# Value matmuls of both key tiles of a head group issued together in an attention stage on one Trainium2 core

## The chip, the cores and the metric

The kernel runs on one NeuronCore of a Trainium2 chip. The metric is the device time of one execution in microseconds (us). TensorE (PE) multiplies and transposes, PEld is its loading of weights, VectorE is DVE, ScalarE is ACT, GpSimd is POOL, SyncE (SP) issues the transfers. Each engine works through its own queue in order and meets the others at semaphores.

## What is computed

Ten stages over x of shape (8, 256, 256): a feed-forward stage, a softmax attention (projection, attention, output), a feed-forward stage again, a gated replacement from a table, a retention (projection, retention, output), and the gate again. The change touches the softmax attention alone:

```python
def _L0_attn_ref(x, w_qkv, w_proj):      # 8 batches, 256 tokens, 16 heads of 16
    qkv = (x @ w_qkv).reshape(Bc, Lc, 3, H, HD)
    q, k, v = (qkv[:, :, 0], qkv[:, :, 1], qkv[:, :, 2])
    q = rope(jnp.transpose(q, (0, 2, 1, 3)), Lc)
    k = rope(jnp.transpose(k, (0, 2, 1, 3)), Lc)
    v = jnp.transpose(v, (0, 2, 1, 3))
    att = jnp.einsum('bhqd,bhkd->bhqk', q, k) * scale
    att = jax.nn.softmax(att, axis=-1)
    out = jnp.einsum('bhqk,bhkd->bhqd', att, v)
    out = jnp.transpose(out, (0, 2, 1, 3)).reshape(Bc, Lc, Dc)
    return out @ w_proj
```

## The kernel before, in words

The attention stage (`attend`, from L651 for TensorE) is unrolled over steps b = 0 to 8, one batch a step, with the rests of batch b - 1 in step b. The orders on the engines are written out by hand.

**Two passes of scores.** The softmax needs the maximum of each row before the exponential. So scores are computed twice. The *first scores* (`first_half`, L533) have queries on the partitions; VectorE takes their row maxima (`maxima`, L1319). A first score f (16 to a batch, f = 0 to 15) is two matmuls into bank f % 2 of PSUM, so there are two banks in turn; `wait(pe, max_done, b * 16 + (f - 1))` lets f begin when the maxima up to f - 2 are out. The *turned scores* (L666) have keys on the partitions, and `less_max` (L673) subtracts the maxima, turned beforehand, by a matmul into the same bank. ScalarE then takes the exponential of four heads at once into `probs` (`exps`, L972).

**Units.** A step has eight units, u = 0 to 7. Unit u makes the turned scores of head group q = u // 2 and key tile j = u % 2, and with them two first scores of a later batch, here called the low one and the high one by their place: in step b, units 0 to 5 do f = 4 to 15 of batch b + 1, units 6 and 7 do f = 0 to 3 of batch b + 2. TensorE's order in a unit is low(0), turned score, low(1), less_max, turned score, high(0), less_max, high(1), two turned scores, two less_max, where 0 and 1 are the two matmuls of a first score; the row halves of the array work two by two. The unit also waits for the exponential of unit u - 2, whose bank it takes. "Pair" means units (0,1), (2,3), (4,5) or (6,7).

**Values.** `values(b, p, q, 0, tiles)` (L613 to L639) multiplies the exponentials of head group q by the values, four matmuls of 32 columns of the array per key tile j, each shown as two instructions, summed over j = 0, 1 in bank 6 + q % 2. At j = 0 it waits for the bank: for q = 1 and 2 that its last reader, VectorE's division of the batch before, is done (`normed`), for q = 3 that the turned maxima have been copied (`mT_ready`). At each j it waits for the exponential. The last one adds to `pv_done`, and ScalarE copies the result (`keep_heads`, L957). In what follows V is one block of values, V(q,j).

**Order before.** Unit 0, V(3,0) of batch b - 1; unit 1, V(3,1) of batch b - 1; unit 2, V(0,0); unit 3, V(0,1), turning of heads 0 of b - 1 (`turn_heads`, L612, into bank 7); unit 4, V(1,0); unit 5, V(1,1), turning of heads 1 (into bank 6); unit 6, V(2,0), `turn_max` for b + 1 (L658); unit 7, V(2,1).

**VectorE's order** in a step (L1396 and around): maxima f = 4 to 11 of b + 1, division of heads 0 of b - 1 (`divide`, L1394 and L1396), maxima 12 to 15, the parts of the maxima (`max_parts`, L1381 to L1387), division of heads 1, maxima 0 to 3 of b + 2.

Of the kernel before, what the change touches and what calls it, by code (L numbers as in the profile page):

```python
# [110 lines left out]
def macaron_kernel(nc, a, out, schedule=SCHEDULE):  # L111
    ctx = ExitStack()
    with ctx:
# [125 lines left out]
        def bank(i, *shape):  # L239
            v = ps[:, i, :]  # L240
            if not shape:
                return v
            names = "abcd"[:len(shape)]
            return v.rearrange(f"p ({' '.join(names)}) -> p {' '.join(names)}",
                               **{c: s for c, s in zip(names, shape)})
# [40 lines left out]
        def wait(eng, s, value):  # L286

            if not (isinstance(value, int) and value <= 0):
                eng.wait_ge(s, value + (START if s in from_one else 0))
# [32 lines left out]
        def stack_landed(eng, r, b):  # L322

            eng.wait_ge(stacked[b % ROPE_BUFS], 16 * STACK_DMAS * (r * (NB // ROPE_BUFS) + b // ROPE_BUFS + 1))
# [124 lines left out]
        def _(pe):  # L449
# [165 lines left out]
            def values(b, p, q, r, tile_of=range(TT)):  # L615

                n = b + r * NB
                for j in tile_of:
                    if j == 0:
                        pe.wait_ge(vaug_ready, n + 1)  # L620
                        if r == 1:
                            wait(pe, o_kept, n * QUADS + q)
                        elif q < 3:
                            wait(pe, o_kept, b * QUADS + (q - 1))
                            if b > 0 and q > 0:
                                wait(pe, normed, b * 2 + (q - 2))
                        else:
                            pe.wait_ge(mT_ready, min(b + 2, NB))
                    if r == 0:
                        pe.wait_ge(exp_done, b * 8 + (2 * q + j + 1))  # L630
                    to = bank(6 + (q % 2 if r == 0 else 0))
                    for g in range(4):
                        h = 8 * (g // 2) + 2 * q + g % 2 if r == 0 else 4 * q + g
                        cols = slice(0, T) if r == 0 or j == 0 else slice(P, T)
                        rhs = probs[:, q % 2, j, g, 0:(T if r == 0 or j == 0 else P)]
                        m = nc.tensor.matmul(to[32 * g:32 * g + 32, cols], vaug[:, p, j, h, :], rhs,  # L636
                                             start=(j == 0), stop=(j == TT - 1), tile_position=(0, 32 * g))
                    if j == TT - 1:
                        m.then_inc(pv_done, 1)  # L639
# [11 lines left out]
            def attend():  # L651
                def turn_max(b, p):
                    pe.wait_ge(m_ready, b + 1)

                    wait(pe, mT_ready, b)
                    wait(pe, o_kept, b * QUADS - 2)
                    for j in range(TT):
                        m = nc.tensor.transpose(bank(7).bitcast(BF16)[:, j * P:(j + 1) * P],  # L658
                                                mparts[:, p, j].rearrange("q c a h -> q (c a h)"), identb[:])
                    m.then_inc(m_turned, 1)  # L660

                def turned_score(b, q, j, g):

                    e, s = g // 2, g % 2
                    rows = slice(64 * e, 64 * e + 64)
                    nc.tensor.matmul(bank(2 + 2 * j + e, 2, T)[:, s, :], stack[rows, b, 2 * q + s, 1, j * P:(j + 1) * P],  # L666
                                     stack[rows, b, 2 * q + s, 0, :], start=True, stop=False)

                def less_max(p, q, j, g):

                    e, s = g // 2, g % 2
                    rows = slice(64 * e, 64 * e + 64)
                    return nc.tensor.matmul(bank(2 + 2 * j + e, 2, T)[:, s, :], minus[rows, 8 * e + 2 * q + s, :], mT[rows, p, :],  # L673
                                            start=False, stop=True)

                pe.wait_ge(in_const, 16 * 2)
                wait(pe, max_done, 2 * PAIRS)
                turn_max(0, 0)
                stack_landed(pe, 0, 1)
                for f in range(4):  # L680
                    for i in range(2):
                        first_half(1, f, i, 0)

                def step(b, p):

                    ahead = iter([(1, f) for f in range(4, 2 * PAIRS)] + [(2, f) for f in range(4)])

                    def first():
                        on, f = next(ahead)
                        if b + on >= NB:  # L690
                            return lambda i: None
                        if f == 0:
                            stack_landed(pe, 0, b + on)
                        return lambda i: first_half(b + on, f, i, 0)

                    def unit(u):
                        q, j = u // 2, u % 2
                        low_first, high_first = first(), first()
                        low_first(0)
                        wait(pe, exp_done, b * 8 + (u - 1))  # L700
                        turned_score(b, q, j, 2)
                        low_first(1)
                        if u == 0:
                            pe.wait_ge(mT_ready, b + 1)
                        less_max(p, q, j, 2)
                        turned_score(b, q, j, 0)
                        high_first(0)
                        less_max(p, q, j, 0)
                        high_first(1)
                        turned_score(b, q, j, 1)  # L710
                        turned_score(b, q, j, 3)
                        less_max(p, q, j, 1)
                        less_max(p, q, j, 3).then_inc(st_done, 1)

                    for u in range(8):
                        if present(b):
                            unit(u)
                            if u >= 2:
                                values(b, p, (u - 2) // 2, 0, (u % 2,))
                        if preceding(b):  # L720
                            if u < 2:
                                values(b - 1, 1 - p, 3, 0, (u,))
                            elif u in (3, 5):
                                turn_heads(b - 1, 1 - p, 0, (u - 3) // 2)
                        if u == 1 and not present(b):
                            turn_out(0, 0, 0)
                        if u == 6 and following(b):
                            turn_max(b + 1, 1 - p)
                unrolled(step)

            def retain():
# [1115 lines left out]
```

## Time and profile before

| | before |
|---|---|
| time, median of 3 runs (lowest, highest) | 618.81 us (617.51, 619.35) |
| the profiled execution's own time | 618.28 us |
| its span | 616.5 us |
| busy: PE, PEld, DVE | 527.3, 383.8, 477.1 us |
| busy: ACT, POOL | 335.2, 234.2 us |
| granted clock of TensorE, mean | 0.972 |
| values of both attention-like stages, L636, 1024 instructions | 69.1 us |
| maxima, L1319, 128 instructions | 82.0 us |
| exponentials, L972, 64 instructions | 71.1 us |
| first scores, L533, 256 instructions | 44.0 us |

The profile is of one execution. Its times are in us from the start of the span; in a timeline the first number is the start, the second the time, and the brackets at the end give how long the engine had been idle and what released it. The attention stage lies between about 150 and 265 us.

### The profile page before, as it was taken

The page shows a single profiled execution, that of the slowest core. Times are in us where ns is not written, and L with a number is a line of the kernel's source. Part 1 is how long each engine was busy: PE and PEld are TensorE (multiplying, and loading weights), DVE is VectorE, ACT ScalarE, POOL GpSimd, SP SyncE. Part 2 cuts the span into 40 slices and gives each one's busy share as a digit, 9 for nine tenths or more (in the row PEclk, how much of TensorE's full clock was granted, in tenths as well). Part 3 has the DMA queues.
Part 4 walks back from the last instruction along what each step waited for, and adds up shares of the span by engine and source line. Part 5 has one row for each costly group of instructions (what it writes and reads, how often), then busy time and mean ns, then how long its engine had stood idle before and what let it go on. Part 6 is the DMA issues. An engine that isn't in the chain of part 4 may idle for free.

```text
span 616.5 us, 12879 instructions
## 1 busy us (share of the span) xinstructions
PE 527.3 (86%) x4504; PEld 383.8 (62%) x4504; DVE 477.1 (77%) x1101; ACT 335.2 (54%) x556; POOL 234.2 (38%) x234
## 2 busy tenths in 40 slices
PE   1599999885999999896899988889998989699882
PEld 1478888663444444475788865568886666476551
DVE  4988877868888888265788689986658889866995
ACT  3647735432777777822877535445536565423542
POOL 2244423457610001001222157643433466644772
PEclk9989999988899999998999999999999899999997
DMA  8600001645600000001000001114556000010232
GB/s 293 233 1 0 1 17 47 165 123 150 189 2 3 1 2 1 3 4 44 17 0 2 1 19 46 39 35 104 146 146 153 3 2 2 1 42 18 69 102 86
DMA packets 41842, 35.62 MB, mean 58 GB/s; under 512 B 3392, under 2 KB 38592, under 8 KB 41792
## 3 DMA queue, kind: packets, MB, share of 16 engines
q1 hardware_dynamic: 40256, 30.75, 17.5%
q0 software_dynamic: 1536, 4.20, 2.4%
q8 instruction: 33, 0.54, 0.4%
q14 instruction: 17, 0.14, 0.1%
HBM read 16.06 MB, written 2.10 MB: 29 GB/s over the span
## 4 chain that ended last, share of the span: by engine, by line
PE 51%; DVE 29%; issue 11%; ACT 4%; DMA 1%; DVEq 1%; POOL 1%; SPq 0%; ACTq 0%; POOLq 0%
PE ps L556 8%; PE ps L636 7%; PE ps L507 6%; PE ps L565 6%; PE ps L493 5%; PE ps L792 4%; PE ps L533 4%; DVE found L1529 4%; PE ps L456 2%; DVE top L1521 2%; PE ps L612 2%; DVE mx L1319 2%; DVE stats L1217 2%; PE ps L666 2%; PE ps L740 2%
## 5 line engine op out<-in xcount | busy, mean ns | idle before, releaser
L1622 POOL TENSOR_TENSOR rstd<-ve,powers 128x2 f32<-128x2 f32 x48 | 37.5, 781 | 207.1 <-DVE ve L1229 205.9
L1319 DVE TENSOR_REDUCE mx<-ps 128x2 f32<-128x512 f32 x128 | 82.0, 684 | 9.5 <-PE ps L533 8.1
L972 ACT ACTIVATE work<-ps,small 128x1024 f32<-128x1024 f32 x64 | 71.1, 1115 | 24.7 <-PE ps L673 24.0
L636 PE MATMUL ps<-work,vaug 128*32 128x256 f32 (+1 forms) x1024 | 69.1, 365 | 9.5 <-DVE vouts L1396 7.1
L507 PE MATMUL ps<-late,stacks 128*128 128x256 f16 x512 | 62.5, 277 | 10.1 <-DVE stacks L1266 10.1
L493 PE MATMUL ps<-late 128*128 128x256 f16 x512 | 60.4, 277 | 6.8 <-DVE late L1257 3.8
L872 ACT ACTIVATE stacks<-ps,b1s 128x256 f32<-128x256 f32 x128 | 51.3, 468 | 21.3 <-PE ps L493 18.4
L556 PE MATMUL ps<-turned_x,wqk 128*128 128x256 f32 x256 | 61.8, 387 | 0.7 <-ACT turned_x L854 0.7
L507 PEld LDWEIGHTS ps<-late,stacks 128*128 128x128 f16 x512 | 50.5, 99 | 17.4 <-DVE stacks L1266 8.8
L1266 DVE SCALAR_TENSOR_TENSOR stacks<-stacks,small 128x1024 f16<-128x1024 f32 x32 | 49.8, 1557 | 14.7 <-ACT stacks L880 14.5
L493 PEld LDWEIGHTS ps<-late 128*128 128x128 f16 x512 | 49.8, 99 | 16.7 <-issue 10.1
L556 PEld LDWEIGHTS ps<-turned_x,wqk 128*128 128x128 f32 x256 | 47.9, 194 | 8.1 <-issue 1.2
L533 PE MATMUL ps<-stacks 64*128 64x256 f16 x256 | 44.0, 283 | 5.7 <-DVE mx L1319 5.6
L666 PE MATMUL ps<-stacks 64*128 64x256 f16 x256 | 48.9, 279 | 0.0
L673 PE MATMUL ps<-mT,late 64*128 64x256 bf16 x256 | 48.6, 277 | 0.0
L1424 DVE TENSOR_TENSOR work<-ps,mT 128x512 f32<-128x512 f32 x64 | 41.6, 677 | 7.3 <-PE ps L740 6.7
L1075 ACT ACTIVATE work<-ps 128x626 f32<-128x626 f32 x32 | 22.1, 691 | 43.5 <-PE ps L820 41.8
L636 PEld LDWEIGHTS ps<-work,vaug 128*32 128x32 f32 x1024 | 24.3, 109 | 34.3 <-issue 18.9
L1683 POOL TENSOR_TENSOR ropes<-turn,ropes 128x1024 f16<-128x1024 f32 x16 | 34.2, 2134 | 29.9 <-ACT ropes L916 29.9
L456 PE MATMUL ps<-ident,turned_x 128*128 128x128 f32 x192 | 31.5, 290 | 15.7 <-POOL turned_x L1773 9.5
L1781 POOL DMA_INDIRECT work<-in_rows,safe x32 | 33.8, 1056 | 28.8 <-issue 24.0
L1330 DVE TENSOR_TENSOR turn<-ps,table 128x1024 f32<-128x1024 f32 x16 | 19.6, 1225 | 32.3 <-PE ps L556 32.3
(139 smaller groups left out, 1126.6 us busy)
## 6 DMA issues: line engine op xcount, KB each, us to landing
stacks<-ropes SPq DMA_DIRECT2D x128, 128.0 KB, 2.7
table<-in_c_tables SPq DMA_DIRECT2D x4, 512.0 KB, 8.1
out_x<-x SPq DMA_DIRECT2D x8, 256.0 KB, 2.2
x<-in_L_attn_x SPq DMA_DIRECT2D x1, 1536.0 KB, 11.4
wqkv<-in_L_attn_w_qkv SPq DMA_DIRECT2D x2, 768.0 KB, 7.0
stacks<-in_w1T SPq DMA_DIRECT2D x1, 1024.0 KB, 5.0
stacks<-in_w2T SPq DMA_DIRECT2D x1, 1024.0 KB, 7.6
vouts<-in_gatewT SPq DMA_DIRECT2D x1, 626.0 KB, 5.3
```

The lines of the kernel that those rows point to most:

```text
L456: m = nc.tensor.transpose(tr_bank[:, k, j * P:(j + 1) * P], xn[:, p, j, k * P:(k + 1) * P], ident[:])
L493: m = nc.tensor.matmul(bank(1 + q, 2, T)[:, f2, :], w1q[:, k, ft * P:(ft + 1) * P], xx[:, p, k, :], start=(i == 0), stop=(i == 2 * KT - 1))
L507: m = nc.tensor.matmul(bank(5 + p, TT, D)[:, j, :], hx[:, p, ft, j * P:(j + 1) * P], w2q[:, ft, :], start=(ft == 0 and hx is hh), stop=(ft ...
L533: m = nc.tensor.matmul(bank(base + e, 2, T)[:, i, :], stack[rows, b, pair, 0, j * P:(j + 1) * P], stack[rows, b, pair, 1, :], start=True, ...
L556: m = nc.tensor.matmul(bank(1 + 2 * p + which, KT, T)[:, c, :], wqk[:, k, which, c, :], xT[:, p, k, :], start=(k == 0), stop=(k == KT - 1))
L636: m = nc.tensor.matmul(to[32 * g:32 * g + 32, cols], vaug[:, p, j, h, :], rhs, start=(j == 0), stop=(j == TT - 1), tile_position=(0, 32 * g))
L666: nc.tensor.matmul(bank(2 + 2 * j + e, 2, T)[:, s, :], stack[rows, b, 2 * q + s, 1, j * P:(j + 1) * P], stack[rows, b, 2 * q + s, 0, :], s ...
L673: return nc.tensor.matmul(bank(2 + 2 * j + e, 2, T)[:, s, :], minus[rows, 8 * e + 2 * q + s, :], mT[rows, p, :], start=False, stop=True)
L872: m = nc.scalar.activation(hf[:, p, ft, :], bank(1 + q, 2, T)[:, f2, :], ACT.Gelu, bias=b1s[:, ft:ft + 1], scale=1.0 / XN_SCALE)
L972: nc.scalar.activation(probs[:, q % 2, j], ps[:, 2 + 2 * j:4 + 2 * j, :].rearrange("p a (b n) -> p (a b) n", b=2), ACT.Exp, scale=sc(S_SCA ...
L1266: V.scalar_tensor_tensor(out=hl[:, p, fs, :], in0=hf[:, p, fs, :], scalar=sc(H_SCALE), in1=hh[:, p, fs, :], op0=ALU.mult, op1=ALU.subtract ...
L1319: V.tensor_reduce(mx[:, p, j, 8 * e + pair:8 * e + pair + 2], bank(base + e, 2, T), AX.X, ALU.max).then_inc(max_done, 1)
```

## The change

The values of both key tiles of a head group are issued together behind the pair's second unit, where before each key tile's stood behind its own unit. The values of head group 3 of the batch before, issued behind units 0 and 1 until now, both go behind unit 1. Turning of heads and `turn_max` keep their places in the loop. No other engine's code changes.

```diff
                     for u in range(8):
                         if present(b):
                             unit(u)
-                            if u >= 2:
-                                values(b, p, (u - 2) // 2, 0, (u % 2,))
+                            if u >= 2 and u % 2 == 1:
+                                values(b, p, u // 2 - 1, 0)
                         if preceding(b):
-                            if u < 2:
-                                values(b - 1, 1 - p, 3, 0, (u,))
+                            if u == 1:
+                                values(b - 1, 1 - p, 3, 0)
                             elif u in (3, 5):
                                 turn_heads(b - 1, 1 - p, 0, (u - 3) // 2)
                         if u == 1 and not present(b):
                             turn_out(0, 0, 0)
```

`values` without its last argument takes both key tiles. The order after is: unit 0, unit 1, V(3,0) and V(3,1) of b - 1; unit 2, unit 3, V(0,0) and V(0,1), turning of heads 0; unit 4, unit 5, V(1,0) and V(1,1), turning of heads 1; unit 6, `turn_max`, unit 7, V(2,0) and V(2,1).

## Rows read from the trace of the kernel before

**Rows 1.** The page, part 1: busy us (share of span) and instructions.

```profile
PE 527.3 (86%) x4504; PEld 383.8 (62%) x4504; DVE 477.1 (77%) x1101; ACT 335.2 (54%) x556; POOL 234.2 (38%) x234
```

**Rows 2.** The chain of waits, 140 to 280 us, by line.

```profile
by line: PE ps L636 22.9%; PE ps L533 14.8%; PE ps L666 7.5%; DVE mx L1319 6.8%; PE ps L792 6.3%; issue 6.2%; PE ps L673 5.7%; DVE vouts L1396 5.0%; PE ps L612 3.9%; DVE recip L1394 2.8%; PE ps L648 2.7%; DVE mrest L1383 2.7%; PE ps L556 2.
```

**Rows 3.** Waits, 158 to 272 us: who waited for whom, us in total, times, longest.

```profile
PEld ps L533 <- DVE mx L1319: 19.4, 59, 0.7
...
PE ps L636 <- DVE vouts L1396: 7.1, 14, 0.8
```

**Rows 4.** Timeline of PEld, weight loads, 201 to 217 us: start, us, instructions, idle before.

```profile
201.25 0.09 PEld L533 LDWEIGHTS ps<-stacks 64*128 64x128 f16 x1 [0.17 <-DVE mx L1319]
...
205.13 0.09 PEld L533 LDWEIGHTS ps<-stacks 64*128 64x128 f16 x1 [0.17 <-issue]
...
206.63 0.19 PEld L636 LDWEIGHTS ps<-work,vaug 128*32 128x32 f32 x8 [0.95 <-issue]
...
208.77 0.09 PEld L533 LDWEIGHTS ps<-stacks 64*128 64x128 f16 x1 [0.41 <-DVE mx L1319]
...
209.21 0.09 PEld L533 LDWEIGHTS ps<-stacks 64*128 64x128 f16 x1 [0.22 <-DVE mx L1319]
...
210.32 0.09 PEld L533 LDWEIGHTS ps<-stacks 64*128 64x128 f16 x1 [0.41 <-DVE mx L1319]
...
210.55 0.09 PEld L533 LDWEIGHTS ps<-stacks 64*128 64x128 f16 x1
...
211.09 0.16 PEld L636 LDWEIGHTS ps<-work,vaug 128*32 128x32 f32 x8 [0.21 <-ACT work L972]
211.66 0.09 PEld L533 LDWEIGHTS ps<-stacks 64*128 64x128 f16 x1 [0.41 <-DVE mx L1319]
...
214.54 0.42 PEld L612 LDWEIGHTS ps<-ident,turned_x 128*128 128x128 f32 x4 [0.41 <-issue]
215.12 0.09 PEld L533 LDWEIGHTS ps<-stacks 64*128 64x128 f16 x1 [0.17 <-DVE mx L1319]
```

**Rows 5.** Timeline of DVE, 202 to 217 us.

```profile
204.76 0.19 DVE L1381 CAST mparts<-mx 128x64 bf16<-128x64 f32 x1
...
205.59 0.25 DVE L1394 RECIPROCAL recip<-ps 128x16 f32<-128x16 f32 x1
...
207.87 2.62 DVE L1319 TENSOR_REDUCE mx<-ps 128x2 f32<-128x512 f32 x4 [0.28 <-PE ps L533]
210.75 2.62 DVE L1319 TENSOR_REDUCE mx<-ps 128x2 f32<-128x512 f32 x4 [0.26 <-PE ps L533]
...
215.23 0.26 DVE L1394 RECIPROCAL recip<-ps 128x16 f32<-128x16 f32 x1 [0.31 <-PE ps L612]
...
215.97 1.28 DVE L1319 TENSOR_REDUCE mx<-ps 128x2 f32<-128x512 f32 x2
```

**Rows 6.** Timeline of all engines, 150 to 176 us, the stage's first maxima.

```profile
151.61 6.86 DVE L1319 TENSOR_REDUCE mx<-ps 128x2 f32<-128x512 f32 x10 [1.09 <-PE ps L533]
```

**Rows 7.** Timeline of all engines, 249 to 273 us, the last step.

```profile
250.02 0.29 PE L666 MATMUL ps<-stacks 64*128 64x256 f16 x2
...
250.56 0.64 PE L636 MATMUL ps<-work,vaug 128*32 128x256 f32 x8
...
250.84 2.12 ACT L972 ACTIVATE work<-ps,small 128x1024 f32<-128x1024 f32 x2
...
260.61 1.07 PE L636 MATMUL ps<-work,vaug 128*32 128x256 f32 x16
...
263.04 1.09 PE L612 MATMUL ps<-ident,turned_x 128*128 128x128 f32 x8
```

**Rows 8.** Windows of 2 us: PE busy (instructions), PEclk granted, DMA share, GB/s.

```profile
146.00:148.00 2.00, 0.00 (x0) 1.00 0.69 175
...
154.00:156.00 2.00, 2.00 (x21) 0.50 0.54 142
...
206.00:208.00 2.00, 1.34 (x20) 1.00 0.00 0
```

## The prediction, made before the kernel was run

> **What bounds the kernel now.** I read the page's busy table first: TensorE is busy for 86% of the span and VectorE for 77% [rows 1], too close to say which sets the pace. The chain of waits over the attention stage comes next [rows 2]: it is passed to and fro between TensorE's lines (values L636, first scores L533) and VectorE's maximum L1319. A chain that changes hands like this is a handshake, and its period, not an engine's busy time, is the time. The waits of the stage name the handshake: 59 times a first-score matmul waits for a maximum, 19.4 us in total; and 14 times a values block waits for a division, 7.1 us [rows 3]. The weight-load timeline gives the period [rows 4]. Step b = 4 starts at 208.77 and the order before it repeats: u4 at 201.25, u6 at 205.13, u0 at 208.77, u2 at 211.66, u4 at 215.12. The pairs (u4,u5), (u6,u7), (u0,u1), (u2,u3) take 3.88, 3.64, 2.89 and 3.46, so a step takes 13.87 us.
>
> Inside a plain pair: u0 starts at 208.77 and its high first score waits until 209.21 for a maximum; u1 starts at 210.32, its high first score is at 210.55 (0.23 behind the start: no wait), V at 211.09 (0.54 behind that), u2 at 211.66 (V is 0.57) [rows 4]. VectorE does four maxima in 2.62 us, 0.655 each, and the batch before it had been followed by 0.26 of nothing, until the next unit's low first scores were written [rows 5]. The ring is only two banks deep: first score f may be written when maximum f-2 is out. So the 2.88 us of a pair are: low first scores written 0.42 after a unit starts (210.32 against a batch of maxima starting at 210.75), two maxima 1.31, 0.04 for the release, 0.54 to the end of the unit, one V of 0.57: 2.88. The other V of the pair lies beside maxima and costs nothing.
>
> **The change, part by part.** All matmuls, waits' targets and transfers stay; only their order on TensorE changes. SyncE, GpSimd, ScalarE and VectorE keep their own orders.
>
> (a) V(j=0) leaves its place between the two units of a pair. Without a V between, the second unit can start 0.43 behind the first's high first score (0.54 less the change of tiling, 0.11). What takes the place of the V: its low first score waits for the first unit's low maximum. Taking the first unit's start as 0: low written 0.42, maximum done 1.08, released 1.12; TensorE was there at 0.23 + 0.43 = 0.66, so it waits 0.46. Its high first score waits for the second maximum, done at 1.73, so it is at 1.77, then 0.54 to the values: 2.31. Queued behind both waits, in TensorE's order, is everything, the joined values included. That maxima do pace units that follow each other with no values between them is seen at the stage's start: VectorE runs ten maxima there without a break in 6.86 us, 0.69 each, and the units that feed it have no values behind them [rows 6].
>
> (b) V(j=0) and V(j=1) become one block. The nearest row is the one place where two blocks already stand together: 16 instructions in 1.07 us against 0.64 for eight [rows 7]. So the second tile adds 0.43, and the block, from its start to the start of what follows, is 0.57 + 0.43 = 1.00. Bounds: 0.38 (a tenth below the row) and 0.57 (no overlap, two blocks of today).
>
> (c) The plain pair becomes 2.31 + 1.00 = 3.31 against 2.88: +0.43. It is the same chain, 0.42 + 1.31 + 0.04 + 0.54, with both tiles' values on it instead of one; VectorE stands idle beside the block (its maxima for the second unit are out at 3.04, before the block ends).
>
> (d) The two waits for divisions go. Today V(q=1,j=0) follows u4 and V(q=2,j=0) follows u6, and each waits for the division (206.63 is such a V, 1.5 us behind u6) [rows 4]. After, both stand one unit later, where the division is long done. But the division still stands in VectorE's queue ahead of the maxima. It starts 0.69 behind the turning of heads (214.54 against 215.23) and holds VectorE for 0.74 (to 215.97, where the next batch of maxima starts) [rows 4, 5]. From the turning's start to u4 is 0.58, so u4's low maximum starts at 0.69 + 0.74 - 0.58 = 0.85 instead of 0.42, and the pair takes 3.31 + 0.43 = 3.74. With the turning (0.58) in the first of them: (u4,u5) 4.32 against 3.88, +0.44. For (u6,u7) the parts of the maxima (204.76 to 205.59) come first [rows 5]; they end at about 4.95 on (u4,u5)'s own clock, before the division can start at 5.01, so they are hidden, and turn_max, issued at 5.56, finds them done with 0.6 to spare. (u6,u7) takes 3.74 against 3.64: +0.10. If that spare were gone the step would pay the excess one for one.
>
> (e) A full step is 3.31 + 3.89 + 4.32 + 3.74 = 15.26 against 13.87, +1.39. Steps b = 1 to 5 are of this kind: +6.95.
>
> (f) The other steps. b = 6: u6 and u7 have no first scores; such a unit has its values 0.54 behind its start (250.02, 250.56) [rows 7], so the pair is 0.43 + 0.22 (turn_max) + 0.54 + 1.00 = 2.2, and today, with the division wait of u6, 1.50 + 0.57 + 0.22 + 0.54 + 0.57 = 3.4 at most: about -1.1 against +1.30 for the three others; taken +0.2. b = 0 has no values before u2 and TensorE is at half clock (0.50 at 154 to 156) for its first units [rows 8]; the second pair is between level and +0.9, the fourth about level since the parts of the maxima bound it both ways: +0.5. b = 7 has no maxima; from u0 to the last heads' turning it takes 263.04 - 250.02 = 13.02 [rows 7]. Two waits of 0.46 for divisions and three changes of tiling go, but ScalarE is next: exponentials stand about 1.0 apart with no gap (two in 2.12) [rows 7], and the last values now need 1.00 behind the last one. Bounds: -1.5 (ScalarE's eight exponentials and four copies without a pause) and 0; taken -0.6.
>
> Sum: 6.95 + 0.2 + 0.5 - 0.6 = 7.05, say +7.0 us. On the profiled execution's own 618.28 us that is 625.3; that execution is 0.5 below the median of 618.81, so against the median it is 625.8. I give 625.5. Later stages only shift.
>
> **Rivals.**
> A. TensorE's own time decides (faster). If the order on TensorE set the pace, a pair's values and changes of tiling would fall from 2 x (0.57 + 0.11) = 1.36 to 1.00 + 0.11, by 0.25, and a step would lose its two division waits, of which the one at 206.63 is 0.73 (1.50 behind u6's start, where an unhindered unit needs 0.77). VectorE's floor comes first: 16 maxima 10.5, parts 0.83 and two divisions 1.48 make 12.8, so a step would fall by up to 1.0, and the stage by 6: about 612.5. For it: 86% busy. Against it: the 59 waits, and that today a high first score waits in every pair. 8%.
> The Trainium skill (TensorE: Matmul & The Clock Gate, section Back-to-back issue gap) gives a warm gap of N/2.4 + 2.5 ns, 109 ns for 256 columns; an unhindered unit and its drain, 0.77 from 210.32 to 211.09 [rows 4], is seven such, so the trace agrees with it, and by that rule alone rival A's saving would be the result. The skill's TensorEngine Tiling, section PSUM Bottleneck, speaks against it: tiling speeds TensorE up but not the emptying of PSUM, which may become the limit.
> B. No change. The joined block's second tile hides wholly beside the first (block 0.57): the plain pair stays at 2.88 and a step at 13.5, -0.3, the stage within 2 us of now: about 617.5. Against it: 1.07 against 0.64 [rows 7]. The last steps would have to give back more than worked out, too. 6%.
> C. Slower by more. Longer pauses on TensorE lower its clock inside the stage. Ahead of the stage TensorE had no matmul from 146 to 148 us and was granted 0.50, the level of 1.2 GHz, at 154 to 156; yet with 1.34 us of work in 206 to 208 it stayed at 1.00 [rows 8]. The new pauses are at most 0.9 us each. If it fell, TensorE's parts of a pair, 0.42 + 0.54 + 1.00, would double at most: +2.0 a pair. It decides from one whole step at that level on, 4 x 2.0 = 8 more than the forecast: 633.5. 3%.
> D. The order isn't what the diff says. TensorE takes its queue in order, so nothing can pull the values back; under 1%, counted with B.
>
> **How the numbers follow.** The forecast 83%, A 8%, B 6%, C 3%. Bounds of the terms: second tile 0.38 instead of 0.43 takes 4 x 0.05 x 5 = 1.0, b = 7 at -1.5 takes 0.9, b = 0 level 0.5: 623; second tile 0.57 adds 4 x 0.14 x 5 = 2.8 and b = 0 at +1.0 with b = 7 at 0 adds 1.1: 629.7. Range 622 to 630, the forecast's own; it leaves out A, B and C, 17%. 0.3% (1.9 us) is about what a measurement of this kernel tells from no change. Faster 0.09, same 0.05, slower 0.86.
>
> **What would show it.** In the profile after: values blocks of 16 instructions of about 1.07 us; plain pairs of 3.3 us; in each pair's second unit two waits of L533 on L1319, near 0.45 (0.9 behind a division) and 0.43; VectorE's maxima in batches of four with pauses of about 0.7 instead of 0.26; no values block waiting for L1396 in b = 1 to 6; VectorE's share lower; all of the time between 155 and 270 us. Wrong would be: second units that start without a wait, a block near 0.6 or above 1.1, turn_max waiting for L1387 in each step, or a granted clock under 1.00 within the stage.

## The result, and the profile after

| | before | after |
|---|---|---|
| median, 21 runs each | 617.82 us | 625.35 us |
| lowest, highest | 615.92, 619.89 | 619.61, 638.82 |
| ratio, 95% interval | | 1.0104 (1.0085 to 1.0122) |
| the profiled execution: time, span | 618.28, 616.5 | 636.42, 634.6 |
| its mean granted clock | 0.972 | 0.947 |

The change makes the kernel slower by 1.0%. The ratio leaves out six of the changed kernel's 21 runs, those more than 1.5% above its fastest, and the profiled execution is one of these six, so its total is not read against the total of before; stage by stage it can be read, and that is what follows. In time the ratio is +6.4 us (5.3 to 7.5); the medians of all 21 runs are 7.5 us apart.

The page's busy line, against [rows 1], and the chain of waits by line from 140 to 280 us, against [rows 2]:

```profile
PE 538.7 (85%) x4504; PEld 393.0 (62%) x4504; DVE 477.8 (75%) x1101; ACT 335.6 (53%) x556; POOL 234.5 (37%) x234
```

```profile
by line: DVE mx L1319 21.6%; PE ps L636 19.8%; PE ps L533 12.8%; issue 8.0%; PE ps L612 6.4%; PE ps L666 4.1%; PE ps L673 3.5%; PE ps L792 3.4%; ACT work L972 2.7%; DVE mrest L1383 2.5%; DVE recip L1394 2.4%; PE ps L556 2.0%; DVE vouts L139
```

TensorE's work in the kernel is the same 4504 instructions. In the stage's chain the maximum L1319 has gone from 6.8% to 21.6%: more of the time is now passed through VectorE, which is what a second unit that waits for maxima looks like.

Waits, 155 to 272 us (who waited for whom, us in total, times, longest), against [rows 3] (there from 158 us on; from 155 on the first of those rows is 20.4 us, 63 times):

```profile
PEld ps L533 <- DVE mx L1319: 34.1, 68, 1.0
...
PE ps L533 <- DVE mx L1319: 11.7, 25, 0.8
```

First scores wait for maxima 34.1 us instead of 19.4 on the weight-load side alone, at most 1.0 at once instead of 0.7. No row of values L636 waiting for the division L1396 is left in this answer; before it stood at 7.1 us, 14 times.

Timeline of weight loads over one full step, u4 to u4, against [rows 4]:

```profile
204.77 0.09 PEld L533 LDWEIGHTS ps<-stacks 64*128 64x128 f16 x1 [0.17 <-issue]
...
206.35 0.09 PEld L533 LDWEIGHTS ps<-stacks 64*128 64x128 f16 x1 [1.03 <-DVE mx L1319]
...
207.49 0.59 PEld L636 LDWEIGHTS ps<-work,vaug 128*32 128x32 f32 x16 [0.21 <-issue]
...
209.08 0.09 PEld L533 LDWEIGHTS ps<-stacks 64*128 64x128 f16 x1 [0.17 <-issue]
...
212.80 0.09 PEld L533 LDWEIGHTS ps<-stacks 64*128 64x128 f16 x1 [0.41 <-DVE mx L1319]
...
213.97 0.09 PEld L533 LDWEIGHTS ps<-stacks 64*128 64x128 f16 x1 [0.62 <-DVE mx L1319]
...
214.57 0.09 PEld L533 LDWEIGHTS ps<-stacks 64*128 64x128 f16 x1 [0.38 <-DVE mx L1319]
...
215.11 0.59 PEld L636 LDWEIGHTS ps<-work,vaug 128*32 128x32 f32 x16 [0.21 <-issue]
216.11 0.09 PEld L533 LDWEIGHTS ps<-stacks 64*128 64x128 f16 x1 [0.41 <-DVE mx L1319]
...
220.01 0.09 PEld L533 LDWEIGHTS ps<-stacks 64*128 64x128 f16 x1 [0.17 <-issue]
```

u4 starts at 204.77, u6 at 209.08, u0 at 212.80, u2 at 216.11 and the next u4 at 220.01: pairs of 4.31, 3.72, 3.31 and 3.90, a step of 15.24 us. In the plain pair from 212.80, unit 1 starts at 213.97, its high first score at 214.57, the joined block (x16) at 215.11, and unit 2 at 216.11, 1.00 behind. In (u4,u5) the second unit starts 1.58 behind the first instead of 1.17, since the division holds VectorE.

VectorE in the same stretch, against [rows 5]:

```profile
213.23 2.48 DVE L1319 TENSOR_REDUCE mx<-ps 128x2 f32<-128x512 f32 x4 [0.83 <-PE ps L533]
216.54 2.48 DVE L1319 TENSOR_REDUCE mx<-ps 128x2 f32<-128x512 f32 x4 [0.83 <-PE ps L533]
220.12 0.26 DVE L1394 RECIPROCAL recip<-ps 128x16 f32<-128x16 f32 x1 [1.10 <-PE ps L612]
```

Its batches of four maxima are now followed by 0.83 of nothing instead of 0.26.

Windows by step (busy time and instructions of PE, PEld, DVE, ACT, POOL; granted clock; DMA share; GB/s), after and then before: step 0, steps 1 to 5, step 6, step 7 up to the last turning of heads, and 46 us from shortly before the start of the retention.

```profile
153.43:167.29 13.86, 12.32 (x146) 6.49 (x146) 12.29 (x21) 9.43 (x11) 9.78 (x11) 0.83 0.67 209
167.29:243.29 76.00, 64.30 (x854) 33.42 (x850) 59.58 (x120) 52.36 (x66) 4.74 (x10) 1.00 0.01 2
243.29:257.02 13.73, 12.09 (x167) 6.31 (x163) 9.52 (x20) 9.84 (x14) 1.62 (x4) 1.00 0.01 2
257.02:268.88 11.86, 11.25 (x160) 6.18 (x157) 2.13 (x6) 10.75 (x15) 0.00 (x0) 1.00 0.02 4
...
464.00:510.00 46.00, 43.74 (x413) 29.45 (x415) 27.05 (x51) 19.98 (x38) 11.54 (x10) 0.63 0.28 70
```

```profile
153.75:167.44 13.69, 13.00 (x148) 6.17 (x150) 11.98 (x21) 9.26 (x11) 9.73 (x11) 0.82 0.70 212
167.44:236.50 69.06, 63.92 (x850) 31.72 (x850) 60.52 (x120) 51.73 (x66) 4.74 (x10) 1.00 0.01 2
236.50:250.02 13.52, 12.46 (x167) 5.99 (x164) 10.17 (x21) 10.45 (x14) 1.62 (x4) 1.00 0.01 2
250.02:263.04 13.02, 11.88 (x160) 5.54 (x157) 2.12 (x6) 10.88 (x15) 0.00 (x0) 1.00 0.01 3
...
458.00:504.00 46.00, 41.61 (x590) 29.77 (x592) 36.52 (x76) 26.78 (x54) 19.51 (x18) 0.96 0.28 70
```

Steps 1 to 5 take 76.00 us instead of 69.06, step 0 13.86 instead of 13.69, step 6 13.73 instead of 13.52, step 7 11.86 instead of 13.02. The attention stage, from its first turned score to the first matmul of the output projection, takes 118.05 instead of 111.89 us: +6.16. From there to the retention's first matmul both take 198.68. The last rows show where the rest of this execution went: around the start of the retention TensorE was granted 0.63 instead of 0.96, and from the start of its first matmul to that of its last (both L740) it took 77.18 instead of 64.85 us.

### The profile page after: what moved, and what is told of

The parts are those of the page before. It is cut to its first block, busy times and chain, and to the rows that moved or that the text cites. A ratio compares the mean times of both kernels' runs of the same rounds, so it can differ in the third digit from the quotient of the medians.

```text
span 634.6 us, 12879 instructions
## 1 busy us (share of the span) xinstructions
PE 538.7 (85%) x4504; PEld 393.0 (62%) x4504; DVE 477.8 (75%) x1101; ACT 335.6 (53%) x556; POOL 234.5 (37%) x234
## 4 chain that ended last, share of the span: by engine, by line
PE 53%; DVE 28%; issue 10%; ACT 4%; DMA 1%; DVEq 1%; POOL 1%; SPq 0%; ACTq 0%; POOLq 0%
PE ps L636 8%; PE ps L556 8%; PE ps L507 6%; PE ps L565 5%; PE ps L493 5%; DVE mx L1319 5%; PE ps L792 4%; PE ps L740 4%; DVE found L1529 3%; PE ps L533 3%; PE ps L612 3%; PE ps L456 2%; DVE top L1521 2%; DVE stats L1217 2%; PE ps L816 1%
## 5 line engine op out<-in xcount | busy, mean ns | idle before, releaser
L1319 DVE TENSOR_REDUCE mx<-ps 128x2 f32<-128x512 f32 x128 | 79.9, 682 | 13.5 <-PE ps L533 12.9
L972 ACT ACTIVATE work<-ps,small 128x1024 f32<-128x1024 f32 x64 | 70.9, 1117 | 33.5 <-PE ps L673 33.5
L507 PE MATMUL ps<-late,stacks 128*128 128x256 f16 x512 | 62.4, 277 | 10.1 <-DVE stacks L1266 10.1
L636 PE MATMUL ps<-work,vaug 128*32 128x256 f32 (+1 forms) x1024 | 68.6, 391 | 2.4 <-DVE work L1424 1.4
L493 PE MATMUL ps<-late 128*128 128x256 f16 x512 | 60.4, 277 | 7.0 <-DVE late L1257 4.0
L533 PE MATMUL ps<-stacks 64*128 64x256 f16 x256 | 45.2, 285 | 19.5 <-DVE mx L1319 17.1
L666 PE MATMUL ps<-stacks 64*128 64x256 f16 x256 | 49.7, 279 | 0.3 <-ACT work L972 0.2
L1668 POOL COPY vaug<-vouts 128x512 f32<-128x512 f32 (+1 forms) x16 | 9.8, 614 | 103.3 <-PE ps L636 103.3
L636 PEld LDWEIGHTS ps<-work,vaug 128*32 128x32 f32 x1024 | 28.9, 117 | 29.1 <-issue 12.9
L533 PEld LDWEIGHTS ps<-stacks 64*128 64x128 f16 x256 | 15.6, 95 | 47.1 <-DVE mx L1319 43.4
```

The lines of the kernel that those rows point to most:

```text
L493: m = nc.tensor.matmul(bank(1 + q, 2, T)[:, f2, :], w1q[:, k, ft * P:(ft + 1) * P], xx[:, p, k, :], start=(i == 0), stop=(i == 2 * KT - 1))
L507: m = nc.tensor.matmul(bank(5 + p, TT, D)[:, j, :], hx[:, p, ft, j * P:(j + 1) * P], w2q[:, ft, :], start=(ft == 0 and hx is hh), stop=(ft ...
L533: m = nc.tensor.matmul(bank(base + e, 2, T)[:, i, :], stack[rows, b, pair, 0, j * P:(j + 1) * P], stack[rows, b, pair, 1, :], start=True, ...
L972: nc.scalar.activation(probs[:, q % 2, j], ps[:, 2 + 2 * j:4 + 2 * j, :].rearrange("p a (b n) -> p (a b) n", b=2), ACT.Exp, scale=sc(S_SCA ...
L1319: V.tensor_reduce(mx[:, p, j, 8 * e + pair:8 * e + pair + 2], bank(base + e, 2, T), AX.X, ALU.max).then_inc(max_done, 1)
```

## The experiments

**What is compared.** "Stage" is the attention stage as above, "step" the median distance from one turning of heads 0 to the next in steps 1 to 6, both from the profile of each kernel. "At the lower clock" is (time x (1 - mean granted clock) x 2), how long TensorE ran at 1.2 instead of 2.4 GHz: the median over the runs that the ratio uses, whose number stands in brackets behind that of all runs.

| kernel | runs | ratio to before (95%) | step | stage | at the lower clock |
|---|---|---|---|---|---|
| before | 21 | 1 | 13.88 | 111.89 | 33.3 beside e1 to e4, 34.0 beside e5 to e8, 34.6 beside e9 to e11, 37.1 beside e12 |
| changed | 21 (15) | 1.0104 (1.0085 to 1.0122) | 15.24 | 118.05 | 34.9 (23.5 to 44.0; all 21: 37.5, up to 71.5) |
| e1, groups 3 and 0 joined | 6 (5) | 1.0120 (1.0076 to 1.0164) | 14.74 | 117.13 | 40.0 |
| e2, groups 1 and 2 joined | 12 (12) | 1.0058 (1.0029 to 1.0086) | 14.38 | 112.89 | 40.4 |
| e3, key tile 0 doubled | 6 (6) | 1.0200 (1.0171 to 1.0229) | 15.62 | 123.93 | 31.5 |
| e4, key tile 1 doubled | 6 (6) | 1.0195 (1.0166 to 1.0223) | 15.26 | 122.53 | 37.1 |
| e5, before, half maxima | 4 (4) | 0.9841 (0.9784 to 0.9899) | 12.91 | 103.98 | 33.5 |
| e6, changed, half maxima | 4 (3) | 0.9868 (0.9799 to 0.9936) | 13.11 | 103.50 | 44.1 |
| e7, changed, one key tile | 8 (8) | 0.9932 (0.9903 to 0.9960) | 13.71 | 108.02 | 36.8 |
| e8, joined in the last two | 12 (12) | 0.9953 (0.9924 to 0.9983) | 13.88 | 109.98 | 33.2 |
| e9, before, later | 6 (6) | 1.0075 (1.0051 to 1.0099) | 14.32 | 115.69 | 34.9 |
| e10, before, later by 1 | 9 (7) | 1.0034 (1.0010 to 1.0058) | 13.92 | 112.82 | 41.0 (33.4 to 43.6; all 9: up to 60.4) |
| e11, changed, later | 6 (6) | 1.0152 (1.0124 to 1.0179) | 15.68 | 119.98 | 37.0 |
| e12, before, all turnings doubled | 6 (6) | 1.0081 (1.0053 to 1.0109) | 14.40 | 116.68 | 36.1 |

The theory is the handshake: a pair lasts 2.31 us (low scores, two maxima, release, rest of the unit) and then the block behind it. The rivals are that TensorE's own time decides, and that joining a block costs something by itself. In every row but e2's the change of the stage alone, set against the time of before, lies within the interval of the ratio.

**One half of the change at a time.**

e1:

```diff
-                            if u >= 2:
+                            if u == 3:
+                                values(b, p, 0, 0)
+                            elif u >= 4:
                                 values(b, p, (u - 2) // 2, 0, (u % 2,))
...
-                            if u < 2:
-                                values(b - 1, 1 - p, 3, 0, (u,))
+                            if u == 1:
+                                values(b - 1, 1 - p, 3, 0)
```

> Only the values of head groups 3 and 0 are joined, behind units 1 and 3; groups 1 and 2 stay one block a unit. Handshake theory (the pair's chain is low scores 0.42, two maxima 1.31, release 0.04, rest of the unit 0.54, and then the block): two pairs of a full step grow from 2.88 to 3.31, the two others stay, a step is +0.86; attention stage +5.8 us, almost the whole of the change's cost. Rival, TensorE's own time: two pairs save 0.25 each, a step -0.5, the stage -3 us. Rival, all of the cost is in the pairs around the divisions: level.

e2:

```diff
-                            if u >= 2:
-                                values(b, p, (u - 2) // 2, 0, (u % 2,))
+                            if u in (2, 3):
+                                values(b, p, 0, 0, (u % 2,))
+                            elif u in (5, 7):
+                                values(b, p, u // 2 - 1, 0)
```

> Only the values of head groups 1 and 2 are joined, behind units 5 and 7, which is where the waits for divisions stood. Handshake theory: a full step grows by 0.46 (the joined block costs, the lost division wait pays part back), but batches 6 and 7, which have few or no first scores, give back 0.9 and 1.4; attention stage +0.2 us, within 1 us of the kernel before. Rival, TensorE's own time: a step loses both division waits (about 1.1) and two changes of tiling, the stage -8 us. Rival that the division waits are worth nothing: as for groups 3 and 0, +5 us.

The steps are 14.74 and 14.38, +0.86 and +0.50 on 13.88, where the handshake gave +0.86 and +0.46, and together they are the +1.36 of the whole change. The stages are +5.24 and +1.00, against +5.8 and +0.2. TensorE's own time, which made both faster, is out. In e2 the removed division waits do pay: its two pairs cost 0.50 where the two plain ones cost 0.86, and the last steps give more back. The totals leave more open: by the ratio e1 is +7.4 us (4.7 to 10.1), which holds its stage of 5.24, and e2 is +3.6 (1.8 to 5.3), more than its stage of 1.00. That is taken up below.

**A longer block without joining.**

e3 (its stop is that of before; e4 has `j == 1` in the first line and `1 == 0` in the last, so that it stops at the second round):

```diff
-                    for g in range(4):
+                    for i, g in enumerate(list(range(4)) * (2 if r == 0 and j == 0 else 1)):
...
-                                             start=(j == 0), stop=(j == TT - 1), tile_position=(0, 32 * g))
+                                             start=(j == 0 and i < 4), stop=(j == TT - 1 and (i >= 4 or r == 1 or 0 == 0)), tile_position=(0, 32 * g))
```

> The order of before, but the matmuls of key tile 0 are issued twice (the first tile's values count double in the output). That lengthens the block behind the even unit, the one on the chain, by 0.43 without joining anything. Handshake theory: +0.43 a pair, steps of about 15.6, attention stage +13 us (no last steps that pay back). A theory by which joining as such costs (an accumulation over both tiles in one block, a wait at its head) has no cause for the same +0.43 here. A theory by which the block behind the even unit is hidden beside maxima: less than half of that.

> The order of before, but the matmuls of key tile 1 are issued twice (the second tile counts double). That lengthens the block that lies beside maxima. Handshake theory: the pair is then set by TensorE itself, 2 x 0.77 + 0.57 + 1.00 = 3.11 against 2.88, about +0.23 a plain pair and +1.33 a step, attention stage +10.7 us, 2.3 less than with the first tile doubled. Rival, TensorE's own time decides already: +0.43 a pair as there, no difference between the two. In full steps the first key tile doubled should give 3.31 a plain pair and this one 3.11.

Weight loads of a plain pair, e3 and then e4:

```profile
211.72 0.09 PEld L533 LDWEIGHTS ps<-stacks 64*128 64x128 f16 x1 [0.41 <-DVE mx L1319]
...
212.16 0.09 PEld L533 LDWEIGHTS ps<-stacks 64*128 64x128 f16 x1 [0.22 <-DVE mx L1319]
...
212.70 0.59 PEld L636 LDWEIGHTS ps<-work,vaug 128*32 128x32 f32 x16 [0.21 <-issue]
...
214.47 0.16 PEld L636 LDWEIGHTS ps<-work,vaug 128*32 128x32 f32 x8 [0.21 <-issue]
215.04 0.09 PEld L533 LDWEIGHTS ps<-stacks 64*128 64x128 f16 x1 [0.41 <-DVE mx L1319]
```

```profile
213.51 0.09 PEld L533 LDWEIGHTS ps<-stacks 64*128 64x128 f16 x1 [0.41 <-DVE mx L1319]
...
214.27 0.16 PEld L636 LDWEIGHTS ps<-work,vaug 128*32 128x32 f32 x8 [0.21 <-issue]
214.84 0.09 PEld L533 LDWEIGHTS ps<-stacks 64*128 64x128 f16 x1 [0.41 <-DVE mx L1319]
...
215.28 0.09 PEld L533 LDWEIGHTS ps<-stacks 64*128 64x128 f16 x1 [0.22 <-DVE mx L1319]
...
215.82 0.59 PEld L636 LDWEIGHTS ps<-work,vaug 128*32 128x32 f32 x16 [0.21 <-ACT work L972]
216.82 0.09 PEld L533 LDWEIGHTS ps<-stacks 64*128 64x128 f16 x1 [0.41 <-DVE mx L1319]
```

Steps of 15.62 and 15.26, stages +12.04 and +10.64: the same +0.43 a pair comes from a longer block with nothing joined, so joining has no price of its own. e4's four pairs, 4.31, 3.74, 3.31 and 3.90, are those of the changed kernel within 0.02, though another block stands behind each even unit: where the odd unit's block is the long one, the other is free. But the expectation for e4's plain pair is refuted, and that its stage of +10.7 came out is luck. It takes 3.31 (213.51 to 216.82), not 3.11, as long as e3's 3.32 (211.72 to 215.04). The rows show why: the unit whose high first score waits is no longer the even one but the odd one, 214.84 with its wait at 215.28, and the long block of 1.00 follows it. So neither block is "hidden". The handshake passes through one unit of the pair, and settles on the one with the longer block: the pair is 2.31 plus the longer of its two blocks. With two of 0.57 that is 2.88, with 0.57 and 1.00 in either order 3.31, and with nothing and 1.00, which is the change, 3.31. e3's step is the longer one by its pair (u6,u7), 4.28 against 3.74 in e4, while its (u4,u5) is 4.11 against 4.31; the long block of that pair stands behind the division wait, which is the likely reason.

**The suspected cause made smaller.**

e5 and e6, before and the changed kernel, each with:

```diff
-                    V.tensor_reduce(mx[:, p, j, 8 * e + pair:8 * e + pair + 2], bank(base + e, 2, T), AX.X, ALU.max).then_inc(max_done, 1)
+                    V.tensor_reduce(mx[:, p, j, 8 * e + pair:8 * e + pair + 2], bank(base + e, 2, T)[:, :, 0:P], AX.X, ALU.max).then_inc(max_done, 1)
...
-                                             ACT.Exp, scale=sc(S_SCALE[0])).then_inc(exp_done, 1)
+                                             ACT.Exp, scale=1e-6).then_inc(exp_done, 1)
```

> The kernel before, with each maximum taken over half of the columns (and the exponential's scale set to a millionth, so that numbers stay finite; maxima and scores in the output are then not the reference's). It halves the suspected cause, the 0.655 of a maximum, to about 0.35 to 0.4. Handshake theory: the chain 0.42 + 0.7 to 0.8 + 0.04 + 0.54 + 0.57 is shorter than TensorE's own 2 x 0.77 + 2 x 0.57 = 2.68, so a plain pair takes 2.68 and the high first scores no longer wait: steps of 12.9 to 13.0, attention stage -7.5 us against the kernel before.

> The changed kernel with the same halved maxima and exponential's scale. Handshake theory: a plain pair is 0.42 + 0.75 + 0.04 + 0.54 + 1.00 = 2.75, or 2.68 at the lower end, so steps of 12.8 to 13.2, level with or below the halved kernel before; with the last two steps' saving the attention stage is 0 to 2.5 us shorter than there, where with full maxima it was 6 us longer. A theory by which joining itself costs (block, accumulation, clock): it stays about 6 us longer.

Weight loads of a plain pair of e6:

```profile
203.18 0.09 PEld L533 LDWEIGHTS ps<-stacks 64*128 64x128 f16 x1 [0.41 <-issue]
...
204.09 0.09 PEld L533 LDWEIGHTS ps<-stacks 64*128 64x128 f16 x1 [0.36 <-DVE mx L1319]
...
204.42 0.09 PEld L533 LDWEIGHTS ps<-stacks 64*128 64x128 f16 x1
...
204.96 0.59 PEld L636 LDWEIGHTS ps<-work,vaug 128*32 128x32 f32 x16 [0.21 <-issue]
205.96 0.09 PEld L533 LDWEIGHTS ps<-stacks 64*128 64x128 f16 x1 [0.41 <-issue]
```

A maximum of half the columns takes 0.38 (two in 0.76). e5's steps are 12.91, e6's 13.11. e5's plain pair takes 2.66 (202.18 to 204.84 in its trace) with no wait before a high first score: there TensorE's own work, forecast at 2.68, is the limit. And the joined version's stage is 0.48 shorter than the split one's, where with full maxima it was 6.16 longer. The plain pair of e6 is 2.78 (203.18 to 205.96) for 0.42 + 0.76 + 0.04 + 0.54 + 1.00 = 2.76. The profile shows no idle time before the high first score at 204.42, but it stands 0.33 behind its unit's start, where an unhindered one stands 0.23 behind, and the second maximum ends at 204.37, so the maxima still set this pair. The joined pair thus costs 0.12 more than the split one, where with full maxima it cost 0.43 more. This is the experiment that settles the cause: the price of the change is the maxima that stand in line with both tiles' values.

**The second tile taken off the chain.** e7 is the changed kernel with:

```diff
-                for j in tile_of:
+                for j in (tile_of if r == 1 else (0,)):
...
-                        pe.wait_ge(exp_done, b * 8 + (2 * q + j + 1))
+                        pe.wait_ge(exp_done, b * 8 + (2 * q + 2))
...
-                                             start=(j == 0), stop=(j == TT - 1), tile_position=(0, 32 * g))
-                    if j == TT - 1:
+                                             start=(j == 0), stop=(j == TT - 1 or r == 0), tile_position=(0, 32 * g))
+                    if j == TT - 1 or r == 0:
```

and the exponential's scale as in e6.

> The changed kernel without the value matmuls of the second key tile (and the exponential's scale at a millionth, so that the sums stay positive). The block behind the odd unit is then 0.57 instead of 1.00. Handshake theory: the plain pair is back at 0.42 + 1.31 + 0.04 + 0.54 + 0.57 = 2.88 as in the kernel before, though TensorE has only half of the values' work, and a step is 13.5 to 13.9; attention stage 3.7 us shorter than before, all of it in steps 6 and 7. Rival, TensorE's own time: with 0.6 less work a pair, pairs well under 2.88.

```profile
192.97 0.09 PEld L533 LDWEIGHTS ps<-stacks 64*128 64x128 f16 x1 [0.41 <-issue]
...
194.75 0.09 PEld L533 LDWEIGHTS ps<-stacks 64*128 64x128 f16 x1 [0.38 <-DVE mx L1319]
...
195.29 0.16 PEld L636 LDWEIGHTS ps<-work,vaug 128*32 128x32 f32 x8 [0.21 <-issue]
195.85 0.09 PEld L533 LDWEIGHTS ps<-stacks 64*128 64x128 f16 x1 [0.41 <-issue]
```

The pair is 2.88 to the hundredth (192.97 to 195.85), with one block of 0.57 in it, the step 13.71 and the stage -3.87. A pair with half of the values' work left out is no shorter than the one of the kernel before.

**A version that beats both.** Batches 6 and 7 have few or no first scores, so there the handshake doesn't hold, and joining should gain:

```diff
-                            if u >= 2:
+                            if b < NB - 2 and u >= 2 or u in (2, 3):
                                 values(b, p, (u - 2) // 2, 0, (u % 2,))
+                            elif u in (5, 7):
+                                values(b, p, u // 2 - 1, 0)
```

> A version meant to beat both: the kernel before for batches 0 to 5, and for batches 6 and 7, which have few or no first scores, the values of head groups 1 and 2 joined behind units 5 and 7. Handshake theory: full steps stay at 13.87, batch 6 gives back 0.9 and batch 7 1.4, attention stage -2.3 us. Rival, joining costs everywhere: +0.5 or more. If joining any block also brings more time at half clock later, as the medians of the two partly joined kernels suggest, the total gains less than the stage.

```profile
246.70 1.07 PE L636 MATMUL ps<-work,vaug 128*32 128x256 f32 x16
...
256.73 1.07 PE L636 MATMUL ps<-work,vaug 128*32 128x256 f32 x16
```

Joined blocks (x16) stand in these two steps; full steps are 13.88 as before, the stage is -1.91, 0.4 less than expected, and the whole 0.9953 of before (0.9924 to 0.9983), 1.5% below the changed kernel. The change was right for two steps of eight.

**Why the totals scatter.** The changed kernel's runs lie between 619.61 and 638.82, with mean clocks from 0.981 to 0.944 in almost the same order. Its extra pauses don't lower the clock in the stage (1.00 in steps 1 to 7 above); the loss is elsewhere. Is that joining, or only that everything behind starts at another time? e9 and e10 double only some turnings of heads, with nothing joined:

```diff
-                for q in range(QUADS):
+                for q in list(range(QUADS)) * (2 if r == 0 and (j == 0 or b in (2, 4)) else 1):
```

(e10 has `j == 0 and b in (2, 4)`, e12 all of r == 0; e11 is the changed kernel with `j == 0 and b < 4`.)

> The attention stage accounts for 6.2 us of the change; the runs' medians moved by 7.5, and the runs of the changed kernel scatter over 19 us. This kernel is the one before with the turning of heads issued twice for heads 0 of every batch and heads 1 of two (ten extra blocks of 0.58 us): it makes the attention stage about 5.8 us longer with nothing joined. Theory that only the later start of the later stages brings more time at TensorE's lower clock there: the time at the lower clock, span x (1 - mean clock) x 2, is above that of before (34 us) as in the changed kernel (37.5 us), scatter of over 10 us, median +7.5 us. Theory that the joined order itself does: 34 us at the lower clock, scatter as before (about 5 us), median +6 us.

> The same with two extra blocks, the attention stage 1.0 to 1.2 us longer, as with only head groups 1 and 2 joined (stage +1.0, median +4.1 us, 40 us at the lower clock). Theory of the later start: median about +4 us, 40 us at the lower clock. Theory of the joined order: median +1.1 us, 34 us. Neither, but chance of the single chips and runs: anything between.

> The changed kernel with four extra turnings of heads 0, attention stage 2.3 us longer than in the changed kernel, 8.5 longer than before. Theory of the later start: the scatter depends on the shift, so the time at the lower clock differs from the changed kernel's 37.5 us. Theory of the joined order: 37 us or more again, median about +10 us on before, scatter over 10 us. Run beside the two others on the same chip.

> The kernel before with all 16 turnings of heads issued twice. Ten extra blocks made the attention stage 3.8 us longer and two 0.93, 0.38 to 0.47 a block, so sixteen should make it 6.1 us longer, the changed kernel's own 6.16, with nothing joined. Theory of the later start: the changed kernel's scatter comes back, 37 us or more at TensorE's lower clock, runs spread over 10 us or more, median +7 to +8 us on before. Theory of the joined order: 34 us, spread of some 4 us, median +6 us.

The delays came out smaller than meant: e9's stage is +3.80 and e12's +4.79. In e12 a doubled turning (x8) is

```profile
201.85 1.09 PE L612 MATMUL ps<-ident,turned_x 128*128 128x128 f32 x8
```

0.43 more than the 0.66 of a single one, and a step with two of them grew by 0.52 only, so part of it must lie beside other work. So e12 is not a twin of the changed kernel in time. e10 is one of e2: its stage is +0.93, e2's +1.00. Their windows at the end of the output stage, e2, then e10, then before:

```profile
284.00:286.00 2.00, 0.32 (x2) 0.35 (x3) 1.86 (x8) 0.00 (x0) 0.82 (x1) 0.71 0.00 0
290.00:292.00 2.00, 0.57 (x4) 0.29 (x4) 1.78 (x4) 0.00 (x0) 0.00 (x0) 0.50 0.01 3
```

```profile
284.00:286.00 2.00, 0.35 (x2) 0.39 (x3) 1.86 (x7) 0.00 (x0) 0.83 (x1) 0.69 0.00 0
290.00:292.00 2.00, 0.57 (x4) 0.33 (x4) 1.81 (x4) 0.00 (x0) 0.00 (x0) 0.50 0.03 4
```

```profile
284.00:286.00 2.00, 1.26 (x6) 1.20 (x7) 1.88 (x5) 0.41 (x1) 0.83 (x1) 0.76 0.00 0
290.00:292.00 2.00, 1.79 (x17) 1.65 (x18) 1.18 (x6) 0.66 (x2) 0.60 (x1) 1.00 0.67 196
```

In these two executions the clock is lowered at the same places. Between the first matmul of the output projection and that of the retention TensorE is at the lower clock for 10.2 us instead of 3.4, and this stretch takes 200.9 us in both instead of 198.68; the retention itself, 64.92 us from first matmul to last in both, is as before (64.85). Nothing is joined in e10, so such an execution needs no joining. Whether the later start brings it is not shown. At the lower clock e10 has 41.0 us in seven runs against 34.6 in fourteen of before beside it, and e2 40.4 against 33.3, which points to it; but by the ratio e10 is +2.1 us (0.6 to 3.6), which holds its stage of 0.93. Other delays cost nothing of the sort: e9 (+3.80) has 34.9 and runs within 3.5 us, e3 (+12.04) 31.5, e12 (+4.79) 36.1 against 37.1 beside it, with runs within 3.6 us. So e10 came out near the theory of the later start, e9 and e12 nearer to that of the joined order, and e11 as neither: the changed kernel, later by another 1.93, stands 9.1 us above before by the medians, has 37.0 at the lower clock and a spread of only 4.6 us.

The clock also differs where no edit reaches. Ahead of the attention stage the instructions are the same in all fourteen kernels, yet in their profiles TensorE spent 10.9 to 19.3 us of that time at the lower clock, and the stage starts between 151.67 and 154.91. Among the other kernels with joined blocks e1 (40.0) and e6 (44.1, three runs) are above their before too, e7 (36.8) and e8 (33.2) hardly or not at all. For the changed kernel's own delay of 6.2 no unjoined twin was run, and whether its spread of 19 us comes from the delay, the order or chance stays open.

## Why the prediction was right, point by point

- **What bounds the kernel.** Right: e5, e6 and e7 show that the chain of two maxima sets the pair. One sentence in it was wrong, that the other V "lies beside maxima and costs nothing". By e4 it costs as soon as it is the longer one; the pair is 2.31 plus the longer block, as long as that is more than TensorE's own work.
- **(a), (b), (c).** The second unit's values start 2.31 behind the pair's start (212.80, 215.11), as worked out; the joined block is 1.07 on the engine and 1.00 to the next unit; the pair 3.31. The first of the two waits was undersized, the second oversized: unit 1 starts 1.17 behind unit 0, not 1.12. VectorE's pause is 0.83 instead of 0.7, since its four maxima in a row take 2.48 and not 2.62. Neither touches the pair: from the start of the first maximum (213.23) to the high first score that waits for the second (214.57) it is 1.34, against the 1.31 + 0.04 of the sum.
- **(d), (e).** Both division waits are gone. The pairs were forecast at 4.32, 3.74, 3.31 and 3.89 and are 4.31, 3.72, 3.31 and 3.90; the step 15.26 and 15.24; steps 1 to 5 +6.95 and +6.94. turn_max finds its parts ready.
- **(f).** Step 6 was forecast at +0.2 and is +0.21, in part by luck: the terms given for it, 2.2 - 3.4 + 1.3, make +0.1. Step 0 was forecast at +0.5 and is +0.17. Step 7 was forecast at -0.6, with -1.5 as its bound, and is -1.16: ScalarE, the next in line, stood idle for 0.29 and 0.28 us before its last two pairs of exponentials, where before four of its last exponentials had waited 0.22 to 0.54 each, and left room for most of the saving. These two are the terms of the sum that were mis-sized: the stage is +6.16, not +7.05.
- **"Later stages only shift".** This step did not hold in every execution. In the profiled one the way from the output projection to the retention does shift as a whole (198.68 both times), but the retention has TensorE at the lower clock for 34.1 us instead of 3.4 and takes 12.3 us more; in the profiles of e2 and e10 it is the other way round, 2.2 us more ahead of the retention and none in it. What decides this is open. On the total it changes little: by the ratio the change costs 6.4 us (5.3 to 7.5), and between runs of like mean clock, 0.970, before has a median of 618.1 and after of 625.0, 6.9 apart; both hold the stage's 6.2 within their spread. That the median of 625.35 us fell beside the forecast of 625.5 is partly luck. The median of before that the forecast was added to, 618.81 from 3 runs, was 1.0 above the one of 21, and the stage was forecast 0.9 too long; against these two, the median of all 21 runs lies 1.1 above the 624.2 that the ratio gives.
- **Rivals.** A (TensorE decides) falls with e1, e6 and e7; what it counts on is there where there are no maxima, in e8. B falls with the block of 1.07. C falls too: the clock stayed at 1.00 in steps 1 to 7; in the profiled execution it was lowered in the retention, 200 us later, where C had not looked. D falls with the blocks of 16 behind the odd units.
- **The page on tiling.** The Trainium skill (TensorEngine Tiling (Array Packing), section PSUM Bottleneck) says that tiling speeds up TensorE and not the emptying of PSUM. The measurements agree here: e7 takes half of the values away and the pair stays at 2.88; e6 halves what the maxima read of PSUM, and the joined pair falls from 3.31 to 2.78 with both tiles in it.

## What to carry to other kernels

Where two engines hand two buffers to and fro, work of the first engine costs by where it stands: the period is the hand-over plus the longest piece of other work between two fillings, as e3, e4 and e7 show it here, until the first engine's own work is longer (e5). So cut such work into equal pieces, one behind each filling, and join pieces only where the second engine has nothing to do. A saving of some pauses and changes of tiling (0.25 a pair by the sum under rival A) is lost against one piece of 0.43 that moves onto the chain.

## What the runs showed of the hardware

Windows of 2 us of TensorE in the changed kernel's retention (busy, instructions, granted clock, DMA share, GB/s):

```profile
472.00:474.00 2.00, 0.96 (x12) 0.54 0.79 200
...
476.00:478.00 2.00, 2.00 (x23) 0.50 0.76 201
...
496.00:498.00 2.00, 2.00 (x21) 0.50 0.00 0
```

From 472 to 474 us TensorE was busy for 0.96 of 2.00 us and the clock fell to 0.50. It is shown busy for the whole of each window from 474 to 506 us and was still granted 0.50; with so low a clock the same work also takes longer, so a full busy row does not tell here that the clock is high. This is a reading of one execution. In the profile of before only 3.4 us of the retention, around 490 to 493, are like this.

How much time an execution spends at the lower clock differs from run to run of one kernel (23.5 to 71.5 us in the changed one), and in part ahead of the edited stage. For effects below 1% the stage's own duration in a profile was the steadier measure: the step lengths of e1 and e2, +0.86 and +0.50, add up to the change's +1.36 to the hundredth, while their ratios, +1.20% and +0.58%, do not add up to its +1.04%.
